# A graph network's middle stage: part of the join during the last span's sum, six feeds instead of three

## The edit

Four of the ten K-tiles of the join (those in SBUF, sums_a) are multiplied between the batches of the last span, one K-tile after nearly every batch; ScalarE copies each block's result to SBUF and GpSimd adds it to x. The join then multiplies the other six, of which four are loaded for the first three blocks ahead of the wait for the last sums. Six feed buffers take the place of three, three one-hot buffers of two. The first loads of layer two are issued at the middle of the batches, and the memset of its row of ones stands at the start of this stage. The stores of x are awaited in layer two and no more at this stage's end. Some tiles of the join are laid into sums_a. The loads of layer two before its loop are taken out.

```diff
-        FEEDS = 3
+        FEEDS = 6
...
+        KJ = KA[1]
+        KC = first_ch[-1] // P
+        KB = KT - KJ
         blocks = [(lo, min(LO, P - lo)) for lo in range(0, P, LO)]
         QL = P // F
+        B = len(blocks)
+        steps_at = [range(n * B * KJ // (NB - 6), (n + 1) * B * KJ // (NB - 6)) if n < NB - 6 else range(0) for n in range(NB)]
+        early_done, early_read, early_step, early_x = sem("early_done"), sem("early_read"), sem("early_step"), sem("early_x")
+        part_early = [sem(f"part_early{b}") for b in range(3)]
...
-            low_oh2 = sb(fold, "low_oh2", [P, 2, LAST * SK, P], bf16)
+            low_oh2 = sb(fold, "low_oh2", [P, 3, LAST * SK, P], bf16)
...
+                    if n == NB // 2:
+                        for h in range(2):
+                            sp.dma_start(hid_sb[0:HR, 0, h * HALF:(h + 1) * HALF],
+                                         hidden[0:1, h * HR:(h + 1) * HR, :].rearrange("a p c -> (a p) c")).then_inc(l1_in[0], 16)
+                        sp.dma_start(idx_sb[:, 0, :], src_col[:, 0:TILES]).then_inc(l1_in[0], 16)
+                        sp.dma_start(dst_sb[:, 0, :], dst_col[:, 0:TILES]).then_inc(l1_in[0], 16)
+                        sp.dma_start(sh_sb[:, 0, :, :].rearrange("p t c -> p (t c)"), sh_col[:, 0:TILES * 4]).then_inc(l1_in[0], 16)
+                        sp.dma_start(base_sb1[:, 0:1], base_f[:, 2:3].to_broadcast([P, 1]),
+                                     allow_slow_non_contiguous=True).then_inc(l1_in[0], 16)
...
+                for b, (lo, n) in enumerate(blocks[0:3]):
+                    sp.dma_start(sums_b[:, b, 0:KC - KJ, 0:n * FW],
+                                 sums_tab[KJ * P:KC * P, lo * FW:(lo + n) * FW].rearrange("(k p) f -> p k f", p=P)).then_inc(part_early[b], 16)
                 for b in range(4):
                     sp.wait_ge(out2[b], 16 * len(range(b, NB, 4)))
                 for b, (lo, n) in enumerate(blocks):
                     if b >= 3:
                         sp.wait_ge(combined, b - 2)
-                    sp.dma_start(sums_b[:, b % 3, :, 0:n * FW],
-                                 sums_tab[KA[1] * P:KT * P, lo * FW:(lo + n) * FW].rearrange("(k p) f -> p k f", p=P)).then_inc(part_in[b % 3], 16)
+                    at = KC if b < 3 else KJ
+                    sp.dma_start(sums_b[:, b % 3, at - KJ:, 0:n * FW],
+                                 sums_tab[at * P:KT * P, lo * FW:(lo + n) * FW].rearrange("(k p) f -> p k f", p=P)).then_inc(part_in[b % 3], 16)
                 for b, (lo, n) in enumerate(blocks):
                     sp.wait_ge(h2_ready, b + 1)
                     sp.dma_start(h2_tab[0:NP * C, :].rearrange("(p c) f -> p (c f)", p=NP)[:, lo * F:(lo + n) * F],
                                  h2_sb[:, lo * F:(lo + n) * F]).then_inc(nodes_out, 16)
-                sp.wait_ge(nodes_out, 16 * (1 + 2 * len(blocks)))
+                sp.wait_ge(nodes_out, 16 * (1 + B))
+
+            @block.gpsimd
+            def _(pool):
+                for b, (lo, n) in enumerate(blocks):
+                    pool.wait_ge(early_read, b + 1)
+                    sums = early_sb[:, b % 2, 0:n * FW].rearrange("p (c f) -> p c f", f=FW)
+                    h1_n, x_n = h1_sb[:, lo:lo + n, 0:F], x_sb[:, lo:lo + n, :]
+                    nc.gpsimd.tensor_tensor(early_own[:, 0:n, :], h1_n, sums[:, :, F:FW].to_broadcast([NP, n, F]), ALU.mult).then_inc(early_step, 1)
+                    pool.wait_ge(early_step, 2 * b + 1)
+                    nc.gpsimd.tensor_tensor(early_lap[:, 0:n, :], sums[:, :, 0:F], early_own[:, 0:n, :], ALU.subtract).then_inc(early_step, 1)
+                    pool.wait_ge(early_step, 2 * b + 2)
+                    nc.gpsimd.tensor_tensor(x_n, x_n, early_lap[:, 0:n, :], ALU.add).then_inc(early_x, 1)
...
+                    for u in steps_at[n]:
+                        b, t = divmod(u, KJ)
+                        lo, cols = blocks[b]
+                        if t == 0 and b >= 2:
+                            pe.wait_ge(early_read, b - 1)
+                        last = nc.tensor.matmul(lap_ps[0:NP, b % 2, 0:cols * FW], of_bin[:, t, :], sums_a[:, t, lo * FW:(lo + cols) * FW],
+                                                start=(t == 0), stop=(t == KJ - 1), skip_group_check=True)
+                        if t == KJ - 1:
+                            last.then_inc(early_done, 1)
 
                 def combine(b):
                     lo, n = blocks[b]
-                    pe.wait_ge(part_in[b % 3], 16 * (b // 3 + 1))
+                    if b < 3:
+                        pe.wait_ge(part_early[b], 16)
+                    else:
+                        pe.wait_ge(part_in[b % 3], 16 * (b // 3 + 1))
                     if b >= 2:
                         pe.wait_ge(x_ready, b - 1)
-                    for t in range(KT):
-                        rows = sums_a[:, t, lo * FW:(lo + n) * FW] if t < KA[1] else sums_b[:, b % 3, t - KA[1], 0:n * FW]
-                        last = nc.tensor.matmul(lap_ps[0:NP, b % 2, 0:n * FW], of_bin[:, t, :], rows, start=(t == 0), stop=(t == KT - 1))
+                    else:
+                        pe.wait_ge(early_read, B)
+                    for t in range(KJ, KT):
+                        if b < 3 and t == KC:
+                            pe.wait_ge(part_in[b], 16)
+                        last = nc.tensor.matmul(lap_ps[0:NP, b % 2, 0:n * FW], of_bin[:, t, :], sums_b[:, b % 3, t - KJ, 0:n * FW],
+                                                start=(t == KJ), stop=(t == KT - 1))
...
+                def early_copy(b):
+                    lo, n = blocks[b]
+                    act.wait_ge(early_done, b + 1)
+                    if b >= 2:
+                        act.wait_ge(early_x, b - 1)
+                    nc.scalar.activation(early_sb[:, b % 2, 0:n * FW], lap_ps[0:NP, b % 2, 0:n * FW], ACT.Copy).then_inc(early_read, 1)
...
+                    for u in steps_at[n - 1] if n else []:
+                        if u % KJ == KJ - 1:
+                            early_copy(u // KJ)
...
-                                  x_sb[:, lo:lo + n, :].rearrange("p c f -> p (c f)")).then_inc(nodes_out, 16)
-
...
+                nc.vector.memset(hid_sb[HR:HR + 1, :, :], 1.0).then_inc(ones_ready, 1)
...
-                    if n >= 2:
-                        dve.wait_ge(summed2, n - 1)
+                    if n >= 3:
+                        dve.wait_ge(summed2, n - 2)
...
+                    dve.wait_ge(early_x, b + 1)
...
-                zero = sp.snap(R * 0)
-                load(0, zero, zero)
+                sp.wait_ge(agg_out, 16 * B)
```

More of the change, by code:

```diff
@@ L509, in gnn_program @@
         of_ready = sem("of_ready")
+        L1_LOADS = 5
+        l1_in = [sem("l1_in0"), sem("l1_in1")]
+        ones_ready, agg_out = sem("ones_ready"), sem("agg_out")
         mid = ExitStack()
@@ L906, in gnn_program @@
         NB = ch_of[-1] // LAST
-        KB = KT - KA[1]
+        KJ = KA[1]
+        KC = first_ch[-1] // P
+        KB = KT - KJ
         blocks = [(lo, min(LO, P - lo)) for lo in range(0, P, LO)]
         QL = P // F
+        B = len(blocks)
+        steps_at = [range(n * B * KJ // (NB - 6), (n + 1) * B * KJ // (NB - 6)) if n < NB - 6 else range(0) for n in range(NB)]
+        early_done, early_read, early_step, early_x = sem("early_done"), sem("early_read"), sem("early_step"), sem("early_x")
+        part_early = [sem(f"part_early{b}") for b in range(3)]
+        hid_sb = sb(mid, "hid_sb", [HR + 1, 2, GE])
+        idx_sb = sb(mid, "idx_sb", [P, 2, TILES], i32)
+        dst_sb = sb(mid, "dst_sb", [P, 2, TILES], i32)
+        sh_sb = sb(mid, "sh_sb", [P, 2, TILES, 4])
+        base_sb1 = sb(mid, "base_sb1", [P, 2])
         fold = ExitStack()
-        with mid, fold:
+        with fold:
             feed2 = sb(fold, "feed2", [P, FEEDS, LAST, SK, PW], bf16)
-            low_oh2 = sb(fold, "low_oh2", [P, 2, LAST * SK, P], bf16)
+            low_oh2 = sb(fold, "low_oh2", [P, 3, LAST * SK, P], bf16)
             sums2_sb = sb(fold, "sums2_sb", [P, 4, LAST, FW])
             sums_b = sb(fold, "sums_b", [P, 3, KB, LO * FW])
+            early_sb = sb(fold, "early_sb", [NP, 2, LO * FW])
+            early_own = sb(fold, "early_own", [NP, LO, F])
+            early_lap = sb(fold, "early_lap", [NP, LO, F])
             own = sb(fold, "own", [NP, LO, F])
             lap = sb(fold, "lap", [NP, LO, F])
-            xc = sb(fold, "xc2", [NP, 2, LO, F])
-            sq = sb(fold, "sq2", [NP, 2, LO, F])
+            xc = sums_a[0:NP, 1, 0:2 * LO * F].rearrange("p (b c f) -> p b c f", b=2, f=F)
+            sq = sums_a[0:NP, 2, 0:2 * LO * F].rearrange("p (b c f) -> p b c f", b=2, f=F)
             mean = sb(fold, "mean2", [NP, 2, LO])
             std = sb(fold, "std2", [NP, 2, LO])
-            h2_sb = sb(fold, "h2_sb", [NP, C * F])
-            h2_t = sb(fold, "h2_t", [P, 2, LO // QL, NP])
+            h2_sb = sums_a[0:NP, 0, 0:C * F]
```

(26 more changed lines are left out.)

## What the kernel has to compute

```python
h = relu(layernorm(x))                                  # x: 12500 nodes x 32
x = x + segment_sum(w[:, None] * (h[col] - h[row]), row)  # layer one, 412500 edges
h = relu(layernorm(x))
# layer two: a radial MLP (8-64-64-256) gives each edge its weights, h[src] is combined
# with them and with edge_sh (4 values) to 32 values per edge
x = x + h @ self_weights / sqrt(8) + segment_sum(messages, dst) / sqrt(16)
```

## Where the time went without the edit

| what | value |
|---|---|
| median of 3 runs | 8675.96 us |
| the profiled execution, its span | 8683.91 us, 8682.1 us |
| busy over the span: PE, DVE, ACT, POOL | 75%, 68%, 56%, 72% |
| POOL gathers of layer two (hs from h_tab) | 3232, 3067.6 us busy, 949 ns each |
| first and last batch of the last span on PE | 4335.63 us, 4496.46 us |
| last PE work of the batches, first of the join | to 4498 us, from 4507.16 us |
| PE busy and granted clock, 4507 to 4590 us | 80.23 of 83 us, 0.98 |

### Profiler output for the unedited kernel

One profiled execution on the slowest core, in us unless ns is written; L12 is line 12 of the kernel. 1 busy time (PEld: TensorE's weight loads), 2 busy tenths in 40 slices (PEclk: granted clock), 3 DMA queues, 4 the chain that ended last, 5 costly groups with the idle time before them and its releaser, 6 DMA issues. The chain is left out here.

```text
span 8682.1 us, 182958 instructions
## 1 busy us (share of the span) xinstructions
PE 6511.7 (75%) x46408; PEld 4545.3 (52%) x46408; DVE 5861.3 (68%) x21319; ACT 4878.7 (56%) x20807; POOL 6288.5 (72%) x6494
## 2 busy tenths in 40 slices
PE   4666666666777677777658888888888888888887
PEld 2333333334444444444346666666666666666666
DVE  6444444466666676677677777777777777777776
ACT  4666666666666666655404555555555555555554
POOL 4777777777777777777605777777777777777776
PEclk6666666666676766767668888888888888888888
DMA  4333333345655765555462222222222222222222
GB/s 163 110 101 101 104 107 99 101 128 155 148 148 147 179 153 145 147 146 137 120 160 61 41 44 44 44 44 42 43 44 44 44 44 41 44 44 44 44 43 46
DMA packets 990226, 791.18 MB, mean 91 GB/s; under 512 B 615721, under 2 KB 889242, under 8 KB 982982
## 3 DMA queue, kind: packets, MB, share of 16 engines
q1 hardware_dynamic: 580544, 502.87, 23.5%
q0 software_dynamic: 209152, 149.21, 8.9%
q10 hardware_dynamic: 200442, 138.01, 5.6%
HBM read 460.04 MB, written 331.50 MB: 91 GB/s over the span
## 5 line engine op out<-in xcount | busy, mean ns | idle before, releaser
L1205 POOL DMA_INDIRECT hs<-h_tab,idx_sb x3232 | 3067.6, 949 | 1267.6 <-issue 930.1
L889 POOL DMA_INDIRECT binned<-load_b,where x3232 | 3182.2, 985 | 1043.4 <-issue 960.9
L1249 PE MATMUL paths_ps<-w_sb,hid_sb 65*128 65x256 f32 x6472 | 1781.7, 424 | 617.7 <-DVE parts L1339 607.6
L1249 PEld LDWEIGHTS paths_ps<-w_sb,hid_sb 65*128 65x128 f32 x6472 | 1312.8, 209 | 1020.4 <-DVE parts L1339 825.8
L1259 PE MATMUL acc_ps<-parts,onehot 128*128 128x248 f32 x6464 | 1797.4, 431 | 54.6 <-DVE parts L1339 54.3
L1220 ACT ACTIVATE scaled<-hs,sh_sb 128x32 f32<-128x32 f32 x3232 | 773.6, 310 | 1821.7 <-DMA hs<-h_tab,idx_sb 1794.7
L1259 PEld LDWEIGHTS acc_ps<-parts,onehot 128*128 128x128 f32 x6464 | 1444.2, 224 | 299.2 <-DVE parts L1339 80.1
L626 PEld LDWEIGHTS rank_ps<-in_bin,ones_b 128*128 128x128 bf16 x2424 | 241.6, 116 | 1803.6 <-DVE in_bin L843 1266.8
L626 PE MATMUL rank_ps<-in_bin,ones_b 128*128 128x294 bf16 (+2 forms) x2424 | 453.6, 311 | 915.8 <-DVE in_bin L843 915.6
L1322 DVE TENSOR_TENSOR prod<-paths_ps,scaled 128x256 f32<-128x256 f32 x2424 | 877.7, 418 | 322.3 <-ACT scaled L1220 322.0
L1227 ACT ACTIVATE dist<-iota_row,delta 128x128 f32<-128x128 f32 x3232 | 1019.9, 386 | 0.0
(11 more groups left out here) (184 smaller groups left out, 9052.2 us busy)
## 6 DMA issues: line engine op xcount, KB each, us to landing
hid_sb<-hidden SPq DMA_DIRECT2D x406, 256.0 KB
dig_sb<-digits SPq DMA_DIRECT2D x202, 512.0 KB
hidden<-hid ACTq DMA_DIRECT2D x202, 512.0 KB
feed<-binned SPq DMA_DIRECT2D x94, 800.0 KB, 6.1
binned<-load_b,where POOLq DMA_INDIRECT x3232
hs<-h_tab,idx_sb POOLq DMA_INDIRECT x3232, 2.4
binned<-zeros SPq DMA_DIRECT2D x41, 800.0 KB
binned<-zeros SPq DMA_DIRECT2D x27, 1075.0 KB
```

The costliest lines, as they stand in the source:

```text
L889: pool.indirect_dma_start(binned, bass.IndirectOffsetOnAxis(ap=where[:, c, t:t + 1], axis=0), load_b[:, c, t, :], None).then_inc(sent[c], 16)
L1205: pool.indirect_dma_start(hs[:, s, t, :], None, h2_tab, bass.IndirectOffsetOnAxis(ap=idx_sb[:, s, t:t + 1], axis=0)).then_inc(got[c], 16)
L1249: last = nc.tensor.matmul(paths_ps[:, c % 2, t, :], hid_sb[:, s, e:e + P], w3_sb[:], start=True, stop=True)
```

## Expected

Layer two's gathers, running back to back, were taken to set the end, so all savings before them count: 16 (batches) + 6 (turn) + 20 (join) + 8 (layer two's start) = 50 us, giving 8626 us, range 8606 to 8646.

## Measured

About level: a run takes 0.3% less time than it did.

The changed kernel takes 8654.62 us (median of 9 runs, 8650.09 to 8655.82) against 8677.56 us for the kernel before on the same chip (9 runs, 8675.63 to 8685.26): the ratio is 0.997, with a 95% interval of 0.996 to 0.9981. That is 23 us faster; 50 us had been forecast. The profiled execution took 8654.62 us (span 8652.8 us) where that of before took 8683.91 us (span 8682.1 us); the latter is one of the longer ones of its kernel, so the two traces lie 29 us apart and the medians 23.

The account below looks back on a forecast made before the run.

Parts of the forecast that it names:

- everything saved in that stage: Between the layers: all 50 us saved lie on the path setting the end, as layer two's gathers run back to back.
- the batches: Summing of 51 batches between the layers: 2.9 us a batch instead of 3.22 us, 16 us saved.
- this disturbance: In the batches: GpSimd's additions may also disturb VectorE; no size given.
- The feeds: In the batches: six feeds in flight should remove most of VectorE's feed waits; no separate size given.
- The turn: From batches to join, where TensorE idled 9.16 us: only two K-tiles fetched late, 6 us saved.
- the join: Blocks after the batches: 5.2 us a block against 7.1 on average over ten blocks, 20 us saved.
- the start of layer two: Before the first gather: indices loaded, memset done, aggregate's stores no longer awaited; 8 us saved.
- The rival: Batches as serial chains: K-tile's 1.4 us added to 44 batches, 62 us against 34 gained, 8704 us; slower given 0.02.

## Looking back

### Why the prediction was wrong

**The direction was right and the size was half: 23 us instead of 50.** The main cause of what was gained is the stage between the layers, 275.7 us before and 237.1 us after. Two steps of the forecast failed. It let everything saved in that stage reach the end, and layer two gave 12.5 us back; and it took 16 us for the batches, which saved 8.5 because GpSimd's additions hold VectorE up. The other terms were short by 3.0 us together.

**The batches were forecast to save 16 us and saved 8.5.** This is the term that was mis-sized, and by two errors that in part cancel. The forecast reckoned 2.9 us for every batch, because TensorE, with a K-tile of the join (one of its ten products of 128 chunks) moved in, would need 2.95 us at half clock. TensorE's granted clock did not stay at half: it is 1.00 in the stretches at pace and 0.84 over all batches, against 0.50 before, when TensorE was busy 78.69 of 162.40 us. A K-tile takes 0.89 us there and hides behind VectorE, and the pace is VectorE's 2.60 us. That alone would have saved 30 us (162.2 to 132.0 us in the kernel without the additions). GpSimd's 11 rounds of three operations then cost about 2.1 us each (4.7 instead of 2.60 us from batch to batch), about 22 us. The forecast had named this disturbance and given it no price. With the additions left out the kernel took 8632.88 us, 47.6 us less than the kernel before on the same chip, and the same 800 operations of VectorE took 129.95 us instead of 152.33. The Trainium skill, page "SBUF — State Buffer", section "Who interferes with whom", says that a VectorE instruction in a two-port mode and a GpSimd instruction exclude each other for the length of a whole instruction. The trace agrees (though no run here shows in which mode these operations go): beside each of GpSimd's 33 operations, which last 0.87 to 1.01 us on a full block, one one-hot operation of otherwise 0.24 us lasts 0.65 to 1.009 us.

**The feeds were judged rightly.** Six feeds in flight were to remove most of VectorE's waits for them, and did. With the changed kernel set back to three feeds VectorE waited again: it took 8676.53 us and the batches 172.7 us, so the other parts' gain is all but cancelled without the depth.

**The turn, the join and the start of layer two were right within 1.2 us each.** The turn is TensorE's wait between the batches and the join, the start the way from the join to the first gather. Forecast were 6, 20 and 8 us (the 20 were 5.2 against 7.1 us over ten blocks, which makes 19); measured were 5.2, 19.0 and 6.8 us. The join went from 7.56 us a late block to 4.9 to 5.1 us, where VectorE's own chain of operations bounds it. The memset moved ahead of the first one-hot tiles cost 0.9 us that no term held: with it put back the first matmul came 6.3 us after the first feed again instead of 7.3.

**That everything saved in the stage would reach the end was wrong.** The forecast took layer two's gathers to run back to back at a fixed pace. They took 4051.2 us from first to last before and 4063.7 us after, and 4058.6 to 4069.0 us in five variants of the changed kernel, though no line of layer two's loop was changed. So 12.5 of the 38.6 us were given back in the profiled execution. By the traces, what they were lost to is an addition of VectorE in that loop, 0.55 us long, with both inputs in SBUF: a gather that starts while it runs is held up. That befell 108 of the 3232 gathers before and 258 after, and made them 5.5 and 16.7 us longer, which is 11.2 of the 12.5 us. The engines stand otherwise to each other after the change: in one of the eight chunks of a loop pass VectorE's products begin 0.11 us later, in another ScalarE's copies 0.09 us later, and the addition then still runs when the next gather starts. With 21 idle operations more in ScalarE's program its lateness was gone, and with it 4.5 of the 5.8 us lost by the gather behind it (gathers 4058.6 us, kernel 8639.68 us). What makes VectorE late, and what moves the third place in the pass where gathers are held up, is open. It is not the tiles' addresses (moved in the kernel before: 4049.6 us; moved back in the changed one: 4066.4 us), not the early loads alone (put back: 4069.0 us), and not 11 more operations on ScalarE or 3 more transfers on SyncE alone (4050.9 and 4053.6 us in the kernel before). No run varied the length of VectorE's program, which the change makes 11 instructions longer.

**The rival did not come about.** It had each batch a serial chain in which TensorE's K-tile adds 1.4 us; with the K-tiles kept and only the additions out, the batches followed each other every 2.6 us.

### What to carry to other kernels

Work put on GpSimd beside VectorE's fast bf16 operations is not free: count its busy time against VectorE's path (here 30 us of it cost 22 us), and take it out once to see the price. A deeper prefetch is worth what the consuming engine then reaches, so price it by that engine's own pace and not by TensorE's clock of before, which doubled here. Where a long loop of gathers on GpSimd follows, compare its length in the two traces even if its code is untouched, and look which operation of VectorE runs when a gather starts: shifts of about 0.1 us between the engines had a part here in giving back a third of the gain made ahead of the loop.

### What the runs showed of the hardware

- TensorE's granted clock was 0.50 over the batches when it was busy 78.69 of 162.40 us, 0.84 with the K-tiles between them, and 0.94 with the K-tiles and no stalls (busy 104.09 of 132.40 us).
- GpSimd's three operations on 98x384 f32 last 0.87, 0.95 and 1.01 us, and beside each one a single one-hot operation of VectorE lasts until about its end: 8 tiles in 3.10 us against 32 in 5.00 us.
- The unchanged loop of layer two took 4049.6 to 4069.0 us from first to last gather over eleven traces. Less the time by which its gathers exceed 0.944 us each, it took 4034.6 to 4034.9 us in all eleven, so the whole difference is in the lengths of gathers.
- A gather of 0.94 us lasted up to 1.34 us when it started while VectorE added two SBUF tiles (128x384 f32, 0.55 us). With 0.15 to 0.50 us of the addition left, all 341 such gathers ended 0.81 to 0.83 us after it; where the addition began after the gather, none was over 0.957 us. The Trainium skill, page "SBUF — State Buffer", section "Who interferes with whom", says that a VectorE instruction with two SBUF inputs contends with a GpSimd instruction that reads SBUF. The traces fit that: the gather was held up only where the addition had started first, and gathers that started beside VectorE's products with a PSUM tile lasted at most 0.958 us in all eleven. The smaller operation with two SBUF inputs that meets gathers (vsh, 128x96, 0.26 us) made them 8.1 to 15.0 us longer together in each trace. No run here takes VectorE's addition away.
